# Self-attention of a decoder layer: turns ahead of the two projections, and a last softmax unit in two parts

### Which function is being tuned?

```python
x = _layernorm(x + attn(x))             # causal, 16 heads of 16, keys and values through a latent of 64
x = _layernorm(x + xattn(x, ctx, mask)) # 16 heads, attention over the 256 columns
x = _layernorm(x + ffn(x))              # square(relu(x @ up)) @ down + routed expert, a layer norm of its own

# attn, where the change acts
K = (X @ WKc_w.T) @ WKu_w.T;  V = (X @ WVc_w.T) @ WVu_w.T;  Q = X @ WQ_w.T + WQ_b
scores = einsum('bhqd,bhkd->bhqk', Q_h, K_h) / sqrt(dh)      # then causal mask
attn = softmax(scores, axis=-1)
out = concat_heads(einsum('bhqk,bhkd->bhqd', attn, V_h)) @ WO_w.T + WO_b
```

### What was edited?

`turn_att1` runs for both halves before `project1` runs for either, and the second turn no longer waits for the copy of the first (they write different PSUM tiles). The last unit's exponentials signal after two heads and again after four; its turns are issued in two parts, the first ahead of `sums1(0)`, the second behind it. VectorE's copy of the last unit waits for the first part (`e1_t_mm` at 4, as before, where 4 now means that part), ScalarE's copy for the second (5).

```diff
@@ tensor
-            def turn1(u):
-                pe.wait_ge(e1_ready, u + 1)
+            def turn1(u, j0=0, j1=UNIT):
+                pe.wait_ge(e1_ready, u + 1 if j0 == 0 else u + 2)
...
-                for j in range(UNIT):
+                for j in range(j0, j1):
                     to = TURNED1_LATE if u == 3 and j >= UNIT // 2 else TURNED1[u]
                     mm = nc.tensor.transpose(to[:, j * P:(j + 1) * P], e1[:, u, j, :], ident_f)
                 mm.then_inc(e1_t_mm, 1)
...
             def turn_att1(c):
                 pe.wait_ge(att1_ready, c + 1)
-                if c > 0:
-                    pe.wait_ge(att1_t_ready, c)
                 nc.tensor.transpose(ATT1_T[c], att1[:, c * P:(c + 1) * P], ident_f).then_inc(att1_t_mm, 1)
...
             turn1(2)
+            turn1(3, 0, UNIT // 2)
             sums1(0)
-            turn1(3)
+            turn1(3, UNIT // 2, UNIT)
             sums1(1)
...
             turn_att1(0)
+            turn_att1(1)
             project1(0)
-            turn_att1(1)
             project1(1)
@@ scalar
                     ins = nc.scalar.activation(e1[:, u, j, :], S1[u][:, j * P:(j + 1) * P], ACT.Exp, bias=nmax1[:, h:h + 1])
-                ins.then_inc(e1_ready, 1)
+                    if j == UNIT - 1 or u == UNITS - 1 and j == UNIT // 2 - 1:
+                        ins.then_inc(e1_ready, 1)
...
-            act.wait_ge(e1_t_mm, UNITS)
+            act.wait_ge(e1_t_mm, UNITS + 1)
             copy(e1_t[:, 3, UNIT // 2:UNIT, :].rearrange("p j k -> p (j k)"), TURNED1_LATE[:, DIM:2 * DIM]).then_inc(e1_t_late, 1)
```

### What did one profiled run look like?

How to read it: one execution, slowest core, us unless ns; L and a number is a source line. 1 busy time by engine, 2 the same in 40 slices (tenths; PEclk the granted TensorE clock), 3 DMA queues, 4 the chain that set the end, 5 groups by cost and what they waited for, 6 DMA issues and landing times.

```text
span 58.7 us, 1242 instructions; the slowest of 8 cores (57.8 to 58.8 us)
## 1 busy us (share of the span) xinstructions
PE 50.4 (86%) x472; PEld 39.5 (67%) x472; DVE 31.2 (53%) x77; ACT 25.2 (43%) x60; POOL 16.7 (28%) x42
## 2 busy tenths in 40 slices
PE   4999999989977999999999999999999999970000
PEld 4968899965635978649566665554999999960000
DVE  0000738597540952999998952025235765328630
ACT  4401155994517890000770789798211553002200
POOL 4789439708800088873000000000000050000000
PEclk9999999999999999999999999999999999999996
DMA  0591299898999500000000000000000000000002
GB/s 0 196 196 59 39 247 308 209 256 262 295 317 359 212 17 0 0 0 0 17 0 0 0 6 0 11 0 0 0 0 0 0 11 0 0 0 0 0 0 89
DMA packets 1590, 4.56 MB, mean 78 GB/s; under 512 B 176, under 2 KB 688, under 8 KB 1328
## 3 DMA queue, kind: packets, MB, share of 16 engines
q1 hardware_dynamic: 1584, 4.48, 26.2%
HBM read 4.34 MB, written 0.13 MB: 76 GB/s over the span
## 4 chain that ended last, share of the span: by engine, by line
PE 75%; DVE 11%; ACT 7%; issue 1%; DVEq 0%
PE T L641 6%; PE T L444 6%; PE T L358 5%; ACT e L668 5%; DVE nmax L791 4%; PE D L444 4%; PE T L485 3%; PE D L485 3%; PE T L453 3%; PE V L655 3%; PE T L620 3%; PE D L655 3%; PE T L423 2%; PE D L375 2%; PE T L576 2%; PE D L453 2%
## 5 line engine op out<-in xcount | busy, mean ns | idle before, releaser
L453 PE MATMUL T<-q_row,k_row 32*128 32x256 f32 x32 | 6.6, 397 | 0.0
L444 PE MATMUL T<-k_row,q 32*128 32x256 f32 x36 | 6.5, 394 | 0.0
L350 POOL TENSOR_TENSOR x_beta<-x,row_sb 128x256 f32<-128x256 f32 x1 | 0.8, 750 | 20.2 <-DVE x L760 20.2
L791 DVE TENSOR_REDUCE nmax<-T 128x2 f32<-128x512 f32 x9 | 5.8, 682 | 0.0
L681 ACT ACTIVATE p<-T 128x512 f32<-128x512 f32 x7 | 4.2, 596 | 2.8 <-PE D L453 2.0
L765 DVE SCALAR_TENSOR_TENSOR q<-V,wq_sb 128x256 f32<-128x256 f32 (+1 forms) x3 | 1.5, 567 | 6.2 <-PE V L524 6.2
L358 PE MATMUL T<-const-bfloat16-1.0 128*128 128x128 bf16 x43 | 4.1, 262 | 0.8 <-PEq L947 0.8
L444 PE MATMUL D<-k_row,q 32*128 32x256 f32 x20 | 4.5, 397 | 0.1
L444 PEld LDWEIGHTS T<-k_row,q 32*128 32x128 f32 x36 | 4.1, 184 | 0.6 <-issue 0.5
L358 PEld LDWEIGHTS T<-const-bfloat16-1.0 128*128 128x128 bf16 x43 | 3.6, 120 | 1.3 <-issue 1.1
L453 PEld LDWEIGHTS T<-q_row,k_row 32*128 32x128 f32 x32 | 4.1, 184 | 0.4 <-DVE q_row L797 0.4
(11 more groups left out here) (164 smaller groups left out, 126.1 us busy)
## 6 DMA issues: line engine op xcount, KB each, us to landing
up_sb<-in_up SPq DMA_DIRECT2D x1, 1024.0 KB, 9.9
down_sb<-in_down SPq DMA_DIRECT2D x1, 1024.0 KB, 13.6
row_sb<-in_row SPq DMA_DIRECT2D x1, 576.0 KB, 6.2
op_sb<-in_out_proj SPq DMA_DIRECT2D x1, 384.0 KB, 4.4
cross_sb<-in_cross SPq DMA_DIRECT2D x1, 326.0 KB, 2.9
expert_sb<-in_expert SPq DMA_DIRECT2D x1, 264.0 KB, 10.8
front_sb<-in_front SPq DMA_DIRECT2D x1, 256.0 KB, 2.7
wq_sb<-in_wq SPq DMA_DIRECT2D x1, 133.0 KB, 2.7
```

The lines of the kernel that those rows point to most:

```text
L444: mm = nc.tensor.matmul(S2_HOME[n][0][:, c * DIM:(c + 1) * DIM], q2[rows, g // 2, c * P:(c + 1) * P], k2_row[rows, g, :], start=True, stop ...
L453: mm = nc.tensor.matmul(T2_HOME[n][0][:, c * DIM:(c + 1) * DIM], k2_row[rows, g, c * P:(c + 1) * P], q2_row[rows, g, :], start=True, stop= ...
L791: nc.vector.reduce_max(nmax2[:, g, :, STRIP * j + MAX_AT + g % 2], S2_HOME[n][0].rearrange("p (c s) -> p c s", c=KC), axis=AX.X, negate=Tr ...
```

### How fast was the old version?

| | before |
|---|---|
| median of 3 runs | 61.08 us (60.79 to 61.28) |
| the profiled execution's own time | 61.01 us |
| its span, first to last instruction, slowest core (core 7) | 58.8 us |
| spans of the 8 cores | 57.8 to 58.8 us |
| busy: PE / DVE / ACT / POOL | 50.4 / 31.2 / 25.2 / 16.7 us |

### Did it help?

New time over old: 0.9895, so faster.

| | before | after |
|---|---|---|
| median of 7 runs each | 60.95 us (60.77 to 61.28) | 60.35 us (60.10 to 60.52) |
| ratio, 95% interval | | 0.9895, 0.9864 to 0.9926 |
| profiled execution's own time | 61.01 us | 60.25 us |
| its span, slowest core | 58.8 us | 58.0 us |

The medians are 0.60 us apart; the ratio's interval means 60.95 x (1 - 0.9926) = 0.45 us to 60.95 x (1 - 0.9864) = 0.83 us. The sum in the prediction was 0.94 us.

A forecast was written before the change was run, and what follows sets the result against it. The prediction took the end of self-attention to be bound by latency, not throughput: a chain of waits alternating between TensorE, ScalarE and VectorE. Its terms, 0.74 + 0.2 = 0.94 us off 61.08, gave 60.1 us, between 59.7 and 60.7.

The forecast's parts named there:

- The projection: End of self-attention: second product queues straight behind the first, starting at 17.49 instead of 18.23; 0.74 us off.
- The pass to the end: Behind the second product: TensorE's products and VectorE's statistics follow at once, so both gains, 0.94 us, pass through.
- The last unit: Self-attention's last unit: exponentials and turns in two parts start both copies earlier; the later copy's gain, about 0.2 us.
- The step that failed: Last unit: ScalarE's part has two turns (0.44 us) after exponentials end at 13.72; copy near 14.21 instead of 14.47.
- the term's second step: Last unit: the later of the two copies' gains, about 0.2 us, is what reaches the sums.
- The way to the slower side: Cross-attention: altered TensorE gaps lower the granted clock; two slices at half speed add 2.9 us, 63.0 us; slower 0.04.

### Why was the prediction right, and which of its terms was too large?

**The main cause.** The forecast was 60.1 us, between 59.7 and 60.7; measured were 60.35. The kernel is faster because the turn of the second attention half and its copy now run beside the turn and copy of the first, so that the second product starts straight behind the first. With that reordering alone the time from the first exponential to the layer norm's statistics fell from 9.49 to 8.76 us, 0.73 us; with the split of the last unit alone it fell by 0.06 us, to 9.43; both together gave 0.79 us, to 8.70. The median went from 60.95 to 60.35 us.

**The projection: right in mechanism and size.** The prediction took 0.74 us off, from 1.17 us between the starts of the two products down to the 0.43 us that one product holds TensorE's queue. The traces show 0.73 us. The old order put three latencies in a row for the second half although its input had been ready since 16.74, when the first copy had just begun. In the trace of the kernel before (slowest core):

```profile
17.06 0.70 PE L423 MATMUL T<-op_sb,att_t 128*128 128x256 f32 x2 [0.37 <-ACT att_t L661]
...
17.59 0.27 PE L418 MATMUL T<-identity,att 128*128 128x128 f32 x1
17.90 0.28 ACT L661 ACTIVATE att_t<-T 128x128 f32<-128x128 f32 x1 [0.90 <-PE T L418]
...
18.23 0.70 PE L423 MATMUL T<-op_sb,att_t 128*128 128x256 f32 x2 [0.37 <-ACT att_t L661]
```

The new order pays for the same copies, 0.28 us each, while TensorE is on the other half. No engine does less work: PE is busy for 50.4 us on the slowest core of both profiles.

**The pass to the end: right.** It was claimed that nothing behind the projection had an input of its own that would come later. From the statistics to the last VectorE instruction the two kernels both take 37.46 to 37.63 us. ScalarE's table load behind the last copy of the attention, 1.28 us, did not become a wait either: it started at 17.61 instead of 18.20, ended at 18.89, and the square root that needs it followed the moments at 19.12.

**The last unit: mis-sized.** The prediction gave the split of the last unit's exponentials and turns 0.2 us, the gain of the later of the two copies behind them; it was worth 0.06 us. With 0.06 in place of 0.2 the sum is 0.80 us instead of 0.94, inside the interval of 0.45 to 0.83 us and no longer above it. The step that failed is that ScalarE's half of the turns would start at once when the last exponential is done. The new order also puts the sums of the first unit (unit 0) between the two parts of the turns. TensorE ran those as 32-column products between full 128-column turns, with 0.17 us without a weight load ahead of them and 0.19 us behind them, and so the second part's weight load started 0.26 us after the last exponential instead of 0.05. That ate the saving of two turns: ScalarE's copy started 4.98 us after the first exponential, against 4.99 before.

With the second part of the turns put ahead of the sums, the copy started at 4.77 us, which is the 0.2 us that was forecast, and shows that the block of sums in between had held it back. But even then only 0.09 us more reached the statistics, since the displaced sums queue behind the turns. So the term's second step, that a gain at the copy is a gain at the sums, was too high as well.

VectorE's copy did start 0.41 us earlier, and that bought next to nothing: the sums of units 1 to 3 stand behind all turns in TensorE's queue, and they started 14.55 - 9.68 = 4.87 us after the first exponential, against 14.36 - 9.48 = 4.88 before. From there TensorE ran them without the pause of 0.22 us that the last unit's sums had before. Before, then after:

```profile
14.36 0.16 PEld L402 LDWEIGHTS V<-e_t,v 128*32 128x32 f32 x8 [0.17 <-DVE e_t L777]
```

```profile
14.55 0.16 PEld L402 LDWEIGHTS V<-e_t,v 128*32 128x32 f32 x8 [0.17 <-DVE e_t L777]
```

The section "Key Properties" of the page "TensorEngine Tiling (Array Packing)" of the Trainium skill says that a change of tiling mode, not just of tile, drains TensorE. The trace agrees: a gap of 0.17 to 0.19 us in the weight loads stands on each side of the 32-column block, while turns that wait for nothing follow each other without one. No run isolates the change of mode, so that it makes the gap is an inference. The kernel before had the gap ahead of that block too, put down to no other engine ("issue"), and hid the one behind it under the wait for the last exponentials:

```profile
13.33 0.16 PEld L402 LDWEIGHTS M<-e_t,v 128*32 128x32 f32 x8 [0.17 <-issue]
...
13.77 0.20 PEld L389 LDWEIGHTS T<-identity,e 128*128 128x128 f32 x2 [0.29 <-ACT e L668]
```

**From 0.79 to 0.60 us.** The time from the first exponential to the statistics fell by 0.79 us, the medians by 0.60 with an interval of 0.45 to 0.83, so the two agree within the measurement. The two profiled executions are 61.01 - 60.25 = 0.76 us apart. That this is so close to 0.79 is in part luck: the slowest core of the kernel after began its exponentials 0.20 us later than the slowest core before, and was 0.15 us faster behind the statistics.

What blurs the times stands mostly ahead of the change. The first exponential starts between 8.65 and 9.68 us over the 16 cores of the two profiles, and that goes with the speed of four early products of TensorE, those that make the first queries. On six cores they took 1.06 us, and the exponentials start at 9.24 to 9.68; the slowest core of each profile is one of the six. On nine cores they took 0.61 to 0.67 us, and the exponentials start at 8.65 to 8.86, but for one core at 9.21 where TensorE had stood 0.93 us for the load of the key and value weights; on one core they took 0.83 us, and it starts at 9.05. Why these products were slower on some cores was not tried.

The second source lies between the first exponential and the statistics. On three of the eight cores of the profiled execution after the change a late input load of the residual cost 0.34 to 0.36 us (9.04 to 9.06 against 8.70). None of the three is the slowest core (57.5 to 57.7 against 58.0 us), so in this execution it cost nothing. In other runs it did. With the projection order alone the two slowest cores (58.4 us) were both late, and with the second part of the turns ahead of the sums the slowest core (58.5 us, the next one 58.0) took 9.73 us where six others took 8.61. The kernel before had no such core in its profile, but the load is issued in the same place in both kernels, and the product that waits for it is reached only 0.08 us earlier. Cutting that load in three and taking the needed piece first left the wait in place on two cores, now on the load of the output weights. How much of the difference between 0.79 and 0.60 us is such lateness in the executions without a profile, and how much is scatter, was not settled.

**The way to the slower side** was a lower granted clock in cross-attention. It didn't come: the granted clock was 1.00, the 2.4 GHz level, from 13 to 45 us on all eight cores in both profiles, and the pass from the statistics to the end took as long as before.

### What carries over to other kernels?

When two independent halves go through the same short chain over several engines (turn, copy, product), issue each step for both halves before the next step; what that is worth is the distance between the starts of the two last steps, less the time that one of them holds its engine, and here that came out to within 0.01 us (0.74 us worked out, 0.73 measured). Before splitting a wait in two to start a part earlier, write down what then stands in the queue between the parts: an instruction that had been hidden under the old wait is now in front of the second part. Judge a gain of this size in a many-core program from a common point in the traces, since the spread between cores ahead of the changed stage can be larger than the gain: here it was 1.0 us against 0.79.

### What did the runs show of the hardware?

Between 128-column turns and a block of 32-column products that followed them, TensorE started no weight load for 0.16 to 0.17 us, and for 0.19 to 0.21 us when it went back to turns whose inputs were ready, on all eight cores of all six kernels here. The rows of the products themselves, whose ends are modelled, show no gap there. The profile may name an engine that was long done for such a gap: the 0.20 us ahead of the second turns was put down to exponentials that had ended 0.26 us before the weight load started.

Four early products with 128 columns took 1.06 us on core 7 of the kernel before and 0.61 us on its core 2, with a granted clock of 1.00 on both from 4 to 7 us. So the granted clock does not show this slower stretch; the durations do. It isn't the first load: its products could start at 3.44 us on core 7 and at 3.76 on core 2, and yet core 7 reached the first exponential 0.80 us later (9.48 against 8.68).

A small load put ahead of a large one delayed it by more than its share of the bytes. With the 128 KB bias piece in front, the load of the output weights (384 KB) took 5.6 to 8.3 us from issue to landing on the eight cores (median 7.2), against 3.4 to 6.0 us (median 4.8) on the 24 cores of the three other kernels profiled on the same chip, where the whole row load is issued behind it. That is half as long again for a third more bytes in the two. The cut load also raised the number of packets in that queue from 1584 to 1872. Why the load took longer was not tried.
